# Output projections by row tile, their residual add and norm moved into the next stage's Block, and one output product moved into its own attention Block, in a two-layer Perceiver kernel

**Profiler page.** One profiled execution on the slowest core, in us unless ns is written; L12 is line 12 of the kernel. 1 busy time (PEld: TensorE's weight loads), 2 busy tenths in 40 slices (PEclk: granted clock), 3 DMA queues, 4 the chain that ended last, 5 costly groups with the idle time before them and its releaser, 6 DMA issues. The chain is left out here.

```text
span 1915.9 us, 32376 instructions
## 1 busy us (share of the span) xinstructions
PE 1717.1 (90%) x10530; PEld 1335.4 (70%) x10530; DVE 1095.4 (57%) x2633; ACT 1115.1 (58%) x2305; POOL 285.3 (15%) x206
## 2 busy tenths in 40 slices
PE   7689999999999999999998989778999999885554
PEld 6468888888888888888874846367777777443222
DVE  3455565556655566655530521467777767438966
ACT  5367777777777777777750410026666666427622
POOL 2000000000000000000000000024555555402900
PEclk9689999999999999999998999889999999985567
DMA  7000000000000000000035041132222222630000
GB/s 272 8 6 4 7 5 3 5 5 5 3 5 5 3 5 5 3 5 3 4 108 213 1 140 69 56 87 62 73 68 73 66 70 65 223 114 1 2 1 11
DMA packets 53762, 89.41 MB, mean 47 GB/s; under 512 B 9489, under 2 KB 19225, under 8 KB 52514
## 3 DMA queue, kind: packets, MB, share of 16 engines
q1 hardware_dynamic: 53090, 87.65, 14.8%
q10 hardware_dynamic: 576, 0.52, 0.1%
HBM read 60.88 MB, written 0.52 MB: 32 GB/s over the span
## 5 line engine op out<-in xcount | busy, mean ns | idle before, releaser
L489 PE MATMUL cross_pc_ps<-layer_ctx_hl,cross_pt_hi 128*128 128x512 f32 x1024 | 371.2, 402 | 1.9 <-DVE cross_pt_lo L641 1.8
L641 DVE TENSOR_TENSOR cross_pt_lo<-cross_t_ps,cross_pt_hi 128x512 fp32r<-128x512 f32 x256 | 165.5, 686 | 333.2 <-ACT cross_pt_hi L584 333.2
L491 PE MATMUL cross_pc_ps<-layer_ctx_hl,cross_pt_lo 128*128 128x256 f32 x1024 | 286.9, 280 | 0.0
L489 PEld LDWEIGHTS cross_pc_ps<-layer_ctx_hl,cross_pt_hi 128*128 128x128 f32 x1024 | 192.4, 188 | 47.7 <-ACT cross_pt_hi L584 2.4
L1848 DVE TENSOR_REDUCE cross_chunk_max<-cross_ps 128x1 f32<-128x512 f32 (+1 forms) x256 | 171.7, 685 | 84.8 <-PE cross_ps L1467 82.8
L491 PEld LDWEIGHTS cross_pc_ps<-layer_ctx_hl,cross_pt_lo 128*128 128x128 f32 x1024 | 193.3, 189 | 3.7
L1606 ACT ACTIVATE cross_probs<-cross_ps 128x512 f32<-128x512 f32 x256 | 145.4, 595 | 83.7 <-PE cross_ps L1497 77.1
L572 ACT ACTIVATE cross_probs<-cross_probs,cross_negmax 128x512 f32<-128x512 f32 x256 | 183.7, 732 | 2.3 <-DVE cross_negmax L663 2.3
L551 ACT ACTIVATE cross_sq_hi<-cross_k_ps 128x512 fp32r<-128x512 f32 x128 | 76.5, 598 | 173.8 <-PE cross_k_ps L448 173.8
L652 DVE CUSTOM_DVE_ANT_0 cross_probs<-cross_s_ps,cross_rrms 128x512 f32<-128x512 f32 x256 | 166.0, 683 | 18.2 <-ACT cross_rrms L564 9.6
L1334 POOL TENSOR_TENSOR cross_halves<-cross_probs 128x512 f32<-128x512 f32 x120 | 153.1, 1305 | 11.4 <-ACT cross_probs L1606 11.4
(11 more groups left out here) (359 smaller groups left out, 3613.8 us busy)
## 6 DMA issues: line engine op xcount, KB each, us to landing
cross_stacks<-cross_k_hi SPq DMA_DIRECT2D x256, 64.0 KB, 2.0
cross_stacks<-cross_k_lo SPq DMA_DIRECT2D x128, 64.0 KB, 2.0
queries_wq<-in_wq SPq DMA_DIRECT2D x4, 1024.0 KB, 8.9
queries_raw<-in_ctxT SPq DMA_DIRECT2D x4, 1024.0 KB, 8.0
queries_raw<-in_ctx SPq DMA_DIRECT2D x4, 1024.0 KB, 5.6
layer_rows_w<-in_wo SPq DMA_DIRECT2D x4, 1024.0 KB, 7.6
layer_wide_w<-in_wq_s SPq DMA_DIRECT2D x4, 1024.0 KB, 13.2
layer_rows_w<-in_wo_s SPq DMA_DIRECT2D x1, 4096.0 KB
```

The lines of the kernel that those rows point to most:

```text
L489: nc.tensor.matmul(pc_ps[:, q, :], pt_hi[:, q, cols], ctx_hl[:, tile, :], start=(tile == 0), stop=False)
L491: last = nc.tensor.matmul(pc_ps[:, q, 0:CD], pt_lo[:, q, cols], ctx_hl[:, tile, 0:CD], start=False, stop=(tile == NT - 1))
L641: nc.vector.tensor_tensor(pt_lo[:, q, :], t_ps[:, q, :], pt_hi[:, q, :].bitcast(F32), ALU.subtract).then_inc(ptlo_done, 1)
```

**Timings so far.**

- median of 3 runs: 1917.53 us (1917.0 to 1918.76)
- profiled execution: 1917.64 us, span 1915.9 us
- TensorE busy: 1717.1 us, 90%
- VectorE busy: 1095.4 us, 57%
- ScalarE busy: 1115.1 us, 58%
- matmuls of the first projection (`rows_w`, `heads`): last one starts about 1028.6 us
- granted TensorE clock 1000 to 1032 us: 1.00
- granted clock 1032 to 1036, 1036 to 1040, 1040 to 1044, 1044 to 1048 us: 0.51, 0.50, 0.71, 1.00
- granted clock 1143 to 1149, 1149 to 1154, 1154 to 1160 us: 0.65, 0.50, 0.92
- granted clock 1684 to 1692, 1692 to 1696, 1696 to 1700 us: 0.72, 0.50, 0.79
- last TensorE sum of layer 1's cross attention / last VectorE add: start 1669.45 us, 1.05 us long / start 1673.56 us, 0.42 us long
- first load of layer 1's self attention is issued: 1674.26 us

**Reference program.**

```python
x = x + L0_xattn(layernorm(x), ctx)      # 16 heads of 128, RMS norm of q and k; out @ Wo (2048 x 512), no bias
x = x + L0_attn(layernorm(x))            # causal, 16 query and 4 key heads of 128; out @ Wo.T + bo (2048 x 512)
x = x + L0_ffn(layernorm(x))             # gate (512 x 8), expert (512 x 512), up, relu squared, down
x = x + L1_xattn(layernorm(x), ctx)      # 16 heads of 32; ctx @ Wo + bo (512 x 512)
x = x + L1_attn(layernorm(x))            # 16 heads of 32, top 64 scores kept of each row; ctx @ Wo + bo
x = x + L1_ffn(layernorm(x))             # two quantised layers
```

**Modification.**

`RowsAndNorm` holds the seam's work in pieces for one row tile each: the projection of row tile q (all k, then the bias), add and norm, the two scale activations, the transposes, the copy to xnT. The first two seams (cross to self attention, self attention to feed forward, both in layer 0) run these pieces at the head of the next stage's Block, where the products that need one row tile alone (`values(q)`, the gate and expert products) come between the two tiles. The self attention of layer 0 now computes values before keys. At the third seam (layer 1) the projection's products are the last work of the cross attention's Block: three of four k for both row tiles with the bias, then the fourth k behind the last normalised group; the add, norm and transpose head the self attention's Block, and with them the loads of its weights, wv first. There `values(0)` comes ahead of the query and key projections and `values(1)` after them, and the wait for the small operands (`small_loaded`) stands ahead of `values(0)`.

```diff
+class RowsAndNorm:
+    def rows(self, nc, pe, q, attnT, n_k, w, w_loaded, bias_row=None):
+        for k in range(n_k):
+            if q == 0 and k * len(w_loaded) % n_k == 0:
+                pe.wait_ge(*w_loaded[k * len(w_loaded) // n_k])
+            last = nc.tensor.matmul(self.y(q), attnT[:, k, q * P:(q + 1) * P], w[:, k, :], start=(k == 0),
+                                    stop=(k == n_k - 1 and bias_row is None))
+        if bias_row is not None:
+            last = nc.tensor.matmul(self.y(q), self.c["ones"][0:1, :], bias_row, start=False, stop=True)
+        last.then_inc(self.rows_done, 1)
+
+    def add_and_norm(self, nc, dve, q, from_here=True):
+        x = self.c["x"][:, q, :]
+        if from_here:
+            dve.wait_ge(self.rows_done, q + 1)
+        nc.vector.tensor_tensor(x, x, self.y(q), ALU.add).then_inc(self.added, 1)
+        dve.wait_ge(self.added, q + 1)
+        nc.vector.bn_stats(self.stats[:, q, :], x).then_inc(self.stats_done, 1)
+        dve.wait_ge(self.stats_done, q + 1)
+        nc.vector.bn_aggr(self.mv[:, q, :], self.stats[:, q, :]).then_inc(self.moments_done, 1)
+        dve.wait_ge(self.rstd_done, q + 1)
+        nc.vector.tensor_scalar(self.xn[:, q, :], x, self.mv[:, q, 0:1], self.rstd[:, q:q + 1], ALU.subtract,
+                                ALU.mult).then_inc(self.normed, 1)
+    # scales: Ln and Exp of tile q's variance on ScalarE; turn: four transposes of tile q;
+    # copy: one ScalarE copy of the turned tile to xnT, then_inc(copied)
...
 # seam 1: self_attention_0 (output_projection "out0" and layernorm_transposed "norm1" are gone)
+                for q in range(QT):
+                    ahead.rows(nc, pe, q, attnT, H, buffers.rows_w, [(s, 16) for s in buffers.wo_loaded])
+                pe.wait_ge(wv_loaded, 16)
+                for q in range(QT):
+                    ahead.turn(nc, pe, q)
+                    values(q)
                 pe.wait_ge(wk_loaded, 16)
...
 # seam 2: feed_forward_0 ("out1" and "norm2" are gone)
+                for q in range(QT):
+                    ahead.rows(nc, pe, q, buffers.heads, H, buffers.rows_w, [(buffers.rows_loaded, 32)], buffers.bo[:])
                 pe.wait_ge(small_loaded, 32)
                 for q in range(QT):
+                    ahead.turn(nc, pe, q)
+                    pe.wait_ge(ahead.copied, q + 1)
                     for k in range(HC):
                         nc.tensor.matmul(gate_ps[:, q, :], xnT[:, k, q * P:(q + 1) * P], gate[:, k, :],
...
 # seam 3, end of cross_attention_1's tensor stream
+            pe.wait_ge(exp_done, 8 * N)
+            pe.wait_ge(output.wo_loaded, 16)
+            pe.wait_ge(bias_loaded, 16)
+            for first, last in ((0, NG - 1), (NG - 1, NG)):
+                pe.wait_ge(norm_chain, 6 * last)
+                for q in range(QT):
+                    for k in range(first, last):
+                        nc.tensor.matmul(ps[:, SCORE + q, :], attnT[:, k, q * P:(q + 1) * P], output.wo[:, k, :],
+                                         start=(k == 0), stop=(k == NG - 1))
+                    if first == 0:
+                        nc.tensor.matmul(ps[:, SCORE + q, :], c["ones"][0:1, :], out_bias, start=False, stop=False)
...
 # Self1Weights.load, now issued at the head of self_attention_1's Block ("out3" and "norm4" are gone)
-        for sem, (name, tile) in zip(self.loaded, self.w.items()):
-            sp.dma_start(tile[:], T[name + "_s1"].rearrange("(k p) n -> p k n", p=P)).then_inc(sem, 16)
+        for i, name in ((2, "wv"), (0, "wq"), (1, "wk"), (3, "wo")):
+            sp.dma_start(self.w[name][:], T[name + "_s1"].rearrange("(k p) n -> p k n", p=P))\
+              .then_inc(self.loaded[i], 16)
         sp.dma_start(self.rows[:], T["rows_s1"]).then_inc(self.small_loaded, 16)
...
 # self_attention_1's tensor stream
+                ahead.turn(nc, pe, 0)
+                pe.wait_ge(ahead.copied, 1)
+                pe.wait_ge(loaded[2], 16)
+                pe.wait_ge(small_loaded, 64)
+                values(0)
+                ahead.turn(nc, pe, 1)
+                pe.wait_ge(ahead.copied, QT)
                 for i in range(4):
                     project(i)
                 pe.wait_ge(proj_read, 8)
-                pe.wait_ge(small_loaded, 64)
                 pe.wait_ge(masks_made, 1)
                 score(0)
                 for i in range(4, 2 * NG):
                     project(i)
-                (values of both row tiles)
+                values(1)
```

More of the change, by code:

```diff
@@ L734, in _, with __init__, scales, turn @@
                 nc.vector.tensor_tensor(c["x"][:, q, :], c["x"][:, q, :], y_ps[:, q, :], ALU.add)
+class RowsAndNorm:
+    def __init__(self, t, c, y, turned, xnT):
+        self.c, self.y, self.turned, self.xnT = c, y, turned, xnT
+        self.stats, self.mv = t.sb("rows_stats", [P, QT, 6]), t.sb("rows_mv", [P, QT, 2])
+        self.logvar, self.rstd = t.sb("rows_logvar", [P, QT]), t.sb("rows_rstd", [P, QT])
+        self.xn = t.sb("rows_xn", [P, QT, HID])
+        self.rows_done, self.added, self.stats_done, self.moments_done, self.log_done, self.rstd_done, self.normed, \
+            self.transposed, self.copied = map(t.sem, (
+                "rows_done", "rows_added", "rows_stats_done", "rows_moments_done", "rows_log_done", "rows_rstd_done",
+                "rows_normed", "rows_transposed", "rows_copied"))
+    def rows(self, nc, pe, q, attnT, n_k, w, w_loaded, bias_row=None):
[19 more added lines that the diff above has]
+                                ALU.mult).then_inc(self.normed, 1)
+    def scales(self, nc, act, q):
+        act.wait_ge(self.moments_done, q + 1)
+        nc.scalar.activation(self.logvar[:, q:q + 1], self.mv[:, q, 1:2], ACT.Ln,
+                             bias=self.c["eps5"][:]).then_inc(self.log_done, 1)
+        act.wait_ge(self.log_done, q + 1)
+        nc.scalar.activation(self.rstd[:, q:q + 1], self.logvar[:, q:q + 1], ACT.Exp,
+                             scale=-0.5).then_inc(self.rstd_done, 1)
+    def turn(self, nc, pe, q):
+        pe.wait_ge(self.normed, q + 1)
+        for k in range(HC):
+            last = nc.tensor.transpose(self.turned(q)[:, k * P:(k + 1) * P], self.xn[:, q, k * P:(k + 1) * P],
+                                       self.c["ident"][:])
+        last.then_inc(self.transposed, 1)
+    def copy(self, nc, act, q):
+        act.wait_ge(self.transposed, q + 1)
+        nc.scalar.activation(self.xnT[:, :, q * P:(q + 1) * P],
+                             self.turned(q).rearrange("p (k t) -> p k t", k=HC), ACT.Copy).then_inc(self.copied, 1)
@@ L752, in allocate_rest @@
         self.xnT = sb("xnT", [P, HC, S])
+        self.bo, self.rows_loaded = sb("bo", [1, HID]), sem("rows_loaded")
         self.wk_loaded, self.wv_loaded = sem("wk_loaded"), sem("wv_loaded")
@@ L773, in cross_attention_0 @@
         buffers.allocate_rest()
[L774 to L781, removed]
 def block_mask(nc, pool, sem, mask, blocks, rows, width):
@@ L808, in load_self_attention_0, with self_attention_0 @@
           .then_inc(buffers.wq_loaded[i], 16)
-def self_attention_0(nc, T, c, buffers, load_next):
+def self_attention_0(nc, T, c, buffers):
     KH = 4
@@ L815, in self_attention_0 @@
         t = Tiles(nc, ctx, "self0", c["finished"])
-        wq, wk, wv, wo = buffers.wide_w, buffers.key_w, buffers.value_w, buffers.rows_w
+        wq, wk, wv = buffers.wide_w, buffers.key_w, buffers.value_w
         wk_loaded, wv_loaded, wq_loaded = buffers.wk_loaded, buffers.wv_loaded, buffers.wq_loaded
         xnT, attnT = buffers.xnT, buffers.heads
[L819 to L825, removed]
+        x_loaded = t.sem("x_loaded")
         with ExitStack() as ctx2:
@@ L839, in self_attention_0, with _ @@
             parts = [(0, slice(0, P)), (1, slice(P, W))]
+            ahead = RowsAndNorm(t, c, lambda q: o_ps[:, q, :], lambda q: q_ps[:, q, :], xnT)
             block = ctx2.enter_context(nc.Block())
+            @block.sync
+            def _(sp):
+                sp.dma_start(c["x"][:], T["x"].rearrange("(t p) n -> p t n", p=P)).then_inc(x_loaded, 16)
+                load_self_attention_0(sp, T, buffers)
+                sp.wait_ge(ahead.rows_done, QT)
+                sp.dma_start(buffers.rows_w[:], T["wo_s0"].rearrange("(h p) n -> p h n", p=P))\
+                  .then_inc(buffers.rows_loaded, 16)
+                sp.dma_start(buffers.bo[:], T["bo_s0"]).then_inc(buffers.rows_loaded, 16)
             @block.gpsimd
@@ L851, in _, with values @@
             def _(pe):
+                def values(q):
+                    pe.wait_ge(ahead.copied, q + 1)
+                    for k in range(HC):
+                        last = nc.tensor.matmul(t_ps[:, q, :], xnT[:, k, q * P:(q + 1) * P], wv[:, k, :],
+                                                start=(k == 0), stop=(k == HC - 1))
+                    last.then_inc(v_done, 1)
+                for q in range(QT):
[4 more added lines that the diff above has]
+                    values(q)
```

(59 more changed lines are left out.)

7 lines of the change are left out of this document (2 added, 5 removed).

**Effect.** The edit saved 0.57% of the run time.

The changed kernel took 1907.37 us (median of 5 runs, 1904.16 to 1909.23); the kernel before took 1917.53 us (median of 5, 1916.98 to 1918.76). The ratio is 0.9943, 95% interval 0.9928 to 0.9957: faster by 0.57%, 10.2 us by the medians. The profiled execution of the change is the slowest of its five, 1909.23 us with a span of 1907.5 us, so the two traces differ by 8.4 us only.

A forecast was written before the change was run, and what follows sets the result against it. At the seams TensorE was taken to wait on a chain through three Blocks, its clock falling to 0.50. Terms of -7.2, -6.6 and +4 made about -10 us, so 1907.5 us, range 1901.5 to 1913.5.

The forecast's parts named there:

- Seam 1: Layer 0, cross to self attention: gap ahead of the keys 7.4 to about 2.6 us, about 3 us slow clock gone; minus 7.2 us.
- Seam 2: Layer 0, self attention to feed forward: like the cross-to-self-attention change, with a 6.7 us gap to the gate products; minus 6.6 us.
- the slow clock: After the waits in layer 0, products start at clock 0.50; about 3 us go at the keys if the clock holds.
- Seam 3: Layer 1, cross to self attention: later loads delay score(0) to about 1710.5 us, about 4 us of VectorE's wait goes; plus 4 us.
- The total: Whole kernel: the three changes sum to about minus 10 us, predicted 1907.5 us; faster 0.89, same 0.08, slower 0.03.
- The way to no gain that was named: Clock still falls at both layer 0 places (6 us back), small operands wait some 4 us more: about 1918 us.

**Why the prediction was right in its total and off in one term.**

**The main cause.** The kernel got faster because TensorE no longer stands still and loses its clock between the two first stages of layer 0 and what follows them. From the last write of the attention heads to the first query projection the trace has 45.5 us instead of 52.6, and from the last bias product to the first up product 14.2 us instead of 19.3: together 12.2 us. The third seam, at the head of layer 1's self attention, gives 3.6 us of that back, where TensorE waits for loads that are issued later. With the projections of the first two seams run k outermost again, and all else of the change kept, the kernel took 1914.66 us, hardly less than the 1917.53 us before, against 1907.37 us with the change. In that run's trace the two seams lose 7.6 of the 12.2 us. So most of the gain hangs on the order by row tile, inside the merged Blocks; the merged Blocks without it keep 4.6 us there, which the third seam mostly takes back. What the order is worth with the Blocks left separate is not known, as no run has it.

**Seam 1, the cross attention's projection to self attention in layer 0: right.** The prediction had minus 7.2 us: a gap ahead of the keys of 7.4 us shrunk to about 2.6, 3 us of slow clock gone, 0.7 us given back for clearing semaphores. The rows have minus 7.1. TensorE is left with two waits of 0.69 us, the keys take 7.07 us instead of 9.98, and the projection starts 0.6 us later behind the last write of the heads. That the clock goes with the wait was shown by the trace of the kernel with the projections run k outermost again: with a wait of 2.18 us ahead of the transposes, where there was none, the clock fell to 0.50 and eight records of the values product that take 3.70 us took 6.30. The projection ahead of the gap is less sure: it took 27.70 us in the change, but 1.5 us more in two of the five traces of the same Block.

**Seam 2, self attention to feed forward: mechanism right, one term mis-sized.** The prediction had minus 6.6 us and supposed that the clock would hold as at seam 1. The rows have minus 5.1. The gaps are the same 0.69 us, but behind tile 0's gate products the granted clock fell (0.56 and 0.59 in two stretches of 2 us), and tile 0's expert products took 5.38 us where tile 1's took 3.68: 1.7 us, which covers the difference of 1.5. The term that was mis-sized is the slow clock: the prediction took all of it as gone. With the expert products ahead of the gate products the clock stayed at 1.00 and this seam shortened to 12.4 us, minus 6.9 against before, though that kernel as a whole took 1910.06 us, 2.7 more than the change, and there is one trace of it. What made the clock fall stays open: tile 1's gate products, behind the same wait, brought no fall. The step that failed was to carry the clock over from one seam to the other; its fall stood in the prediction only as a way to no gain, for both seams together.

**Seam 3, cross to self attention in layer 1: right, sign and size.** The prediction said that the projection would end 5 us sooner, that the loads would start only then, that the small operands would land 14 us after the first issue because they stand behind 4 MB in one queue, that score(0) would be 8 us late, and that the shorter tail of the values product would give back 4 of these. Measured: the projection ends 5.1 us sooner; values(0) starts 14.7 us after the first issue, after a wait of 11.15 us that ends with the last small load; score(0) is 8.2 us late (37.1 us behind the last normalised group instead of 28.9); and VectorE's wait behind its first search fell from 5.45 to 0.76 us, which leaves plus 3.6, where plus 4 was said; counted to the end of the span it is plus 2.8. Two runs bear this out: with this seam alone as before the distance from the last normalised group to the end of the first search was 48.3 us again (51.7 in the change, 48.2 before) and the kernel took 1905.54 us, and with the small operands issued ahead of the matrices TensorE's wait fell to 4.18 us, that distance to 44.9 us, and the kernel took 1901.71 us. The Trainium skill, page "DMA: Bandwidth & Descriptors", section "Queues, rings and completion order", says that each DMA engine consumes the descriptors of a ring in ring order; the trace agrees: the last small load, 8 KB and issued 5.2 us behind wv, held TensorE until 9.5 us after its own issue.

**The total: nearer than it deserved.** The prediction said 1907.5 us and the median is 1907.37; that they agree to 0.1 us is luck. By the rows the three seams sum to minus 8.6 us, not minus 10. Behind the first search another 0.8 us was gained net, with 1.5 us in one product of layer 1's feed forward, where the clock came back sooner (7.59 us instead of 9.12), and some of it lost elsewhere; the prediction did not have this. The stretches ahead of and between the seams took 1.0 us more. That makes the 8.4 us by which the traces differ. The profiled execution of the change was the slowest of its five, 1.9 us above the median, so where the rest of the medians' 10.2 us lies was not traced; stretches that the change does not touch vary by up to 5 us from trace to trace.

**The way to no gain that was named** had the clock falling at both seams and a still longer wait for the small operands. The first came half true at seam 2, for 1.7 us; the second by 0.7 us. The kernel with the projections k outermost, at 1914.66 us, shows how the first could have taken most of the gain away.

**What to carry to other kernels.**

Where a stage ends in a product and a norm, finish the product one row tile at a time, so that the first tile's norm lies under the second tile's product; here it paid twice, once for the wait and once for the clock, which a wait of some 2 us cost 2.6 us on the eight records behind it. When a stage's loads are moved to its own start, put the small operands ahead of the big ones in the queue: a single wait for four small loads behind 4 MB held TensorE for 11.15 us, and 4.18 us were left with them in front. To wait for each small load only where it is used may help too; that was not run. And measure a change of ten microseconds in a kernel of two thousand from row to row, since the stages that were not touched moved by as much as half of it.

**What the runs showed of the hardware that was not expected.**

- With the same gap of 0.69 us, the clock fell in one place and not in another. Behind tile 0's gate products (8 columns, 1.06 us) the granted clock fell to between 0.50 and 0.56 at seam 2 in three traces (the change, the third seam put back, small operands first), and the expert products took 5.38 us in each. With the wide expert products first it stayed at 1.00 in the one trace there is. Narrow products alone do not explain it: tile 1's gate products, of the same form and behind the same gap, were followed by expert products of 3.68 us in all three. What differs ahead of tile 0's is a one-row bias product (1.12 us) in place of wide ones; no run takes it away, so the cause stays open. The Trainium skill, page "TensorE: Matmul & The Clock Gate", section "Part 1: The HAM clock gate", has it that TensorE runs at half rate by default and that activity lifts it to full rate; the trace agrees in that the clock came back from 0.50 to 1.00 while the wide expert products ran.
- The same code can meet either clock: behind the 1.41 us wait ahead of the first projection that projection took 27.70 us in three traces of this Block (the change, small operands first, k outermost) and 29.26 and 29.23 us in the two others (the third seam put back, expert products first), where the granted clock was 0.50 in about its first 3 us.
